# Two places instead of one for the code rows of a graph kernel's chunk loop

### What does this kernel compute?

```python
def _L0_gnn_ref(x, edge_index, W, b):
    ei = jnp.concatenate([edge_index, jnp.stack([self_idx, self_idx], axis=0)], axis=1)
    row, col = (ei[0], ei[1])
    h = jnp.einsum('nd,od->no', x, W) + b
    deg = jnp.zeros((num_nodes,), dtype=h.dtype).at[row].add(1.0)
    deg_inv_sqrt = deg ** (-0.5)
    norm = deg_inv_sqrt[row] * deg_inv_sqrt[col]
    msg = norm[:, None] * h[col]
    return jax.ops.segment_sum(msg, row, num_segments=num_nodes)

x = x + _L0_gnn_ref(_layernorm(x, axis=-1), edge_index, L0_gnn_W, L0_gnn_b)
```

### What was edited?

The loop's code rows get two places in `more_hot`, at elements 0 and 4096, and the parity of the turn chooses one. The addresses within the loop are now computed in registers. `more_used` starts at 2 instead of 1. The counts copied out of PSUM stay between the two places (elements 2048 to 3583). The ring chunks keep `count` and `edge`.

```diff
+MORE = 4096
...
-                hot.append(more_hot[:, 0:4 * HOT].rearrange("p (a n) -> p a n", a=4))
...
-                    pool.iota(iota[:, 0:LOW], [[1, LOW]], ...).then_inc(more_used, 1)
+                    pool.iota(iota[:, 0:LOW], [[1, LOW]], ...).then_inc(more_used, 2)
...
+                    def count_more(side):
+                        for a in range(4):
+                            code = more_hot[:, bass.ds(side + (a * HOT + LOW), P)]
+                            for c_, wd_, at in pieces(a):
+                                mm = pe.matmul(cnt[:, at:at + wd_], code, more_hot[:, bass.ds(side + (a * HOT + c_), wd_)],
+                                               start=False, stop=False, skip_group_check=True)
+                        return mm
...
                                     pe.wait_ge(more, turn_ + 1)
-                                    count(RING, False).then_inc(more_used, 1)
+                                    side = nc.s_assert_within(pe.snap((turn_ & 1) * MORE), 0, MORE, ...)
+                                    count_more(side).then_inc(more_used, 1)
...
+                    def edge_more(side, t, at):
+                        for a in range(4):
+                            k = bass.ds(at[a], 1)
+                            dve.tensor_scalar(more_hot[:, bass.ds(side + (a * HOT + LOW), P)], iota[:, 0:P], edges[:, 1, k], -float(P * (4 * t + a)), ALU.subtract, ALU.is_equal)
+                            ins = dve.tensor_scalar(more_hot[:, bass.ds(side + a * HOT, LOW)], iota[:, 0:LOW], edges[:, 0, k], None, ALU.is_equal)
+                        return ins
...
+                                    side = nc.s_assert_within(dve.snap((turn_ & 1) * MORE), 0, MORE, ...)
                                     dve.wait_ge(more_used, turn_ + 1)
-                                    edge(RING, t, at).then_inc(more, 1)
+                                    edge_more(side, t, at).then_inc(more, 1)
...
                             if s == 0:
-                                dve.wait_ge(more_used, 1)
+                                dve.wait_ge(more_used, 2)
```

More of the change, by code:

```diff
@@ L341, in _ @@
                     pool.iota(chunk_hi, [[1, CH]], base=1, channel_multiplier=0, allow_small_or_imprecise_dtypes=True).then_inc(numbers, 1)
-                    pool.iota(iota[:, 0:LOW], [[1, LOW]], base=0, channel_multiplier=0, allow_small_or_imprecise_dtypes=True).then_inc(more_used, 1)
+                    pool.iota(iota[:, 0:LOW], [[1, LOW]], base=0, channel_multiplier=0, allow_small_or_imprecise_dtypes=True).then_inc(more_used, 2)
                     pool.wait_ge(raw_ok, 1)
@@ L603, in _ @@
                                     pe.wait_ge(more, turn_ + 1)
-                                    count(RING, False).then_inc(more_used, 1)
+                                    side = nc.s_assert_within(pe.snap((turn_ & 1) * MORE), 0, MORE, skip_runtime_bounds_check_because="one of two places")
+                                    count_more(side).then_inc(more_used, 1)
                                 done = pe.snap(done + n)
@@ L863, in _ @@
                                           for a in range(4)]
+                                    side = nc.s_assert_within(dve.snap((turn_ & 1) * MORE), 0, MORE, skip_runtime_bounds_check_because="one of two places")
                                     dve.wait_ge(more_used, turn_ + 1)
-                                    edge(RING, t, at).then_inc(more, 1)
+                                    edge_more(side, t, at).then_inc(more, 1)
                                 done = dve.snap(done + n)
```

### Where does the old version spend its time?

The page is one execution under the profiler, slowest core; times in us unless marked ns, Lnnn a source line. Parts: engine busy times, 40 slices in busy tenths (PEclk is TensorE's granted clock), DMA queues, the critical chain, the costliest instruction groups (busy, mean ns, idle before and its releaser), DMA issues.

```text
span 1283.2 us, 18022 instructions
## 1 busy us (share of the span) xinstructions
PE 1196.7 (93%) x7204; PEld 638.2 (50%) x7204; DVE 669.2 (52%) x1342; ACT 427.2 (33%) x547; POOL 147.6 (12%) x235
## 2 busy tenths in 40 slices
PE   3899889998699999998899999999999999999994
PEld 2455445454466666664444555555444444444441
DVE  7877775887365555555663432231334443444343
ACT  4444444544454444443554112322112011111110
POOL 3000000143000000003521000000000121112100
PEclk9999999999799999999999999999999999999996
DMA  9600113154887777665641212321122200011001
GB/s 369 263 18 30 34 33 129 50 214 181 315 293 241 237 235 238 226 217 176 210 168 43 83 48 66 116 82 34 66 99 82 99 1 33 33 50 50 33 17 45
DMA packets 53225, 159.02 MB, mean 124 GB/s; under 512 B 6122, under 2 KB 6506, under 8 KB 53136
## 3 DMA queue, kind: packets, MB, share of 16 engines
q1 hardware_dynamic: 35760, 94.17, 21.0%
q0 software_dynamic: 9024, 33.56, 7.5%
q10 hardware_dynamic: 8352, 30.09, 6.8%
HBM read 109.68 MB, written 48.11 MB: 123 GB/s over the span
## 4 chain that ended last, share of the span: by engine, by line
PE 68%; DVE 2%; DMA 2%; issue 1%; ACT 1%; POOL 1%; DVEq 0%; ACTq 0%; SPq 0%
PE ps_t L1834 8%; PE ps_e L1331 8%; PE ps_t L1864 8%; PE ps_t L1816 8%; PE ps_e L1316 8%; PE ps_t L1789 7%; PE ps_t L1883 7%; PE ps_t L1826 7%; PE ps_t L1903 3%; PE ps_e L1299 2%; PE ps_t L1912 1%; PE ps_t L1776 1%; DMA BIG<-results,slot_i 0%; DMA BIG<-n 0%; PE ps_t L1873 0%
## 5 line engine op out<-in xcount | busy, mean ns | idle before, releaser
L1331 PE MATMUL ps_e<-BIG 128*128 128x512 f16 (+1 forms) x576 | 128.1, 380 | 0.0
L578 PE MATMUL ps_l<-BIG 128*128 128x512 f16 x480 | 114.2, 389 | 6.3 <-DVE BIG L731 3.9
L1364 DVE SCALAR_TENSOR_TENSOR BIG<-BIG 128x1024 f16<-128x1024 f32 x68 | 82.3, 1224 | 64.7 <-ACT BIG L1185 64.0
L1789 PE MATMUL ps_t<-BIG 128*128 128x512 f16 x480 | 108.6, 388 | 6.4 <-ACT BIG L1682 6.4
L1316 PE MATMUL ps_e<-BIG 128*128 128x336 f16 (+2 forms) x864 | 111.5, 291 | 1.5 <-ACT BIG L1190 0.8
L1864 PE MATMUL ps_t<-BIG,X 128*128 128x512 f16 x480 | 105.2, 380 | 0.0
L1834 PE MATMUL ps_t<-BIG,X 128*128 128x512 f16 x480 | 103.9, 380 | 0.0
L1816 PE MATMUL ps_t<-BIG 128*128 128x512 f16 (+2 forms) x576 | 103.1, 340 | 0.0
L1316 PEld LDWEIGHTS ps_e<-BIG 128*128 128x128 f16 x864 | 79.6, 98 | 33.2 <-ACT h L1197 1.1
L623 PE MATMUL ps_l<-BIG 128*128 128x512 f16 x400 | 88.4, 379 | 0.9 <-DVE BIG L896 0.9
L1331 PEld LDWEIGHTS ps_e<-BIG 128*128 128x128 f16 (+1 forms) x576 | 59.0, 104 | 59.0
(11 more groups left out here) (246 smaller groups left out, 1553.7 us busy)
## 6 DMA issues: line engine op xcount, KB each, us to landing
BIG<-w SPq DMA_DIRECT2D x60, 512.0 KB, 4.4
xs<-BIG SPq DMA_DIRECT2D x3, 3584.0 KB, 31.7
X<-x SPq DMA_DIRECT2D x18, 512.0 KB, 8.1
results<-BIG ACTq DMA_DIRECT2D x16, 512.0 KB, 4.6
stage_t<-s SPq DMA_DIRECT2D x32, 256.0 KB, 3.4
g_row<-xs ACTq DMA_DIRECT2D x14, 512.0 KB, 4.5
rows<-BIG SPq DMA_DIRECT2D x10, 512.0 KB, 2.6
xres<-X ACTq DMA_DIRECT2D x10, 512.0 KB, 4.0
```

The costliest lines, as they stand in the source:

```text
L578: mm = pe.matmul(h_ps[:, h, :], xT[:, j % 2, a, k, :], w[:, k, b, h * HALF:(h + 1) * HALF], start=bool(first and (j or i % 3 == 0)), stop= ...
L1331: mm = pe.matmul(y_ps(m)[:, h * HALF:(h + 1) * HALF], hT[:, a, k, at:at + n], w2s[:, k, b, h * HALF:(h + 1) * HALF], start=(k == 0 and a + ...
L1364: dve.scalar_tensor_tensor(lo_, src, WS, hi_, ALU.mult, ALU.subtract).then_inc(w_lo, 1)
L1789: mm = pe.matmul(ps[:, 4 + 2 * (j % 2) + h, :], XT[:, k, a, j * P:(j + 1) * P], halves[:, h, k, b, :], start=(k == 0 and a + b == 0), stop ...
```

### How long did it take before?

| what | value |
|---|---|
| time, median of 3 | 1288.11 us (1287.96 to 1288.36) |
| the profiled execution | 1284.92 us, span 1283.2 us |
| TensorE matmul busy | 1196.7 us (93%) |
| VectorE busy | 669.2 us (52%) |
| code operations on `more_hot`, 128 wide (L747) | 56, so 14 turns of the loop in ten tiles |
| tiles with two turns | 4; the other 6 have one |
| TensorE's waits for codes in `more_hot`, 35 to 206 us | 9.2 us in 5 waits, longest 2.1 us |
| TensorE's waits for codes in the ring, 35 to 206 us | 6.8 us in 8 waits, longest 0.9 us |
| TensorE matmul busy, 98 to 120 us | 22.00 of 22.00 us |
| TensorE matmul busy, 145 to 165 us | 16.92 of 20.00 us |

### What was predicted before the run?

The TensorE-VectorE hand-over was taken to bound the counting stage, mostly busy TensorE the rest. 1288.1 us less 17 us of waiting plus 5 us of register work gave 1276 us, range 1270.5 to 1285.

### Faster or slower?

The edit saved 1.1% of the run time.

The changed kernel took 1272.72 us in the median of 4 runs (1272.45 to 1273.27), beside 1288.03 us (1282.94 to 1288.36) for the kernel before: a ratio of 0.9888, 95% interval 0.9867 to 0.991. In a second series on another occasion it took 1272.60 us beside 1286.84 us, ratio 0.9895 (0.9877 to 0.9912).

The account below looks back on a forecast made before the run.

Parts of the forecast that it names:

- The 17 us that could go: Counting stage, four two-turn tiles: about 4.25 us of TensorE waiting in each can go, 17 us in all.
- The three waits that the forecast names for a tile: TensorE in a two-turn tile: 2.04 us for second-turn codes, 0.89 us for the ring code, 0.82 us for the next tile's first.
- The 5 us given back: Loop register additions: 1 us a two-turn tile on VectorE, a few tenths on TensorE, 4 to 6 us in all.
- One-turn tiles hide the added work: Tiles with one loop turn: VectorE has slack there and should hide the added register additions.
- The strongest way to the other side: Register work drains TensorE's queue in all 14 turns, 21 us at 1.5 us each, ending at 1292 us; chance of slower 0.08.
- The size by medians: Whole kernel: the counting-stage saving should reach the end, taking 1288.1 us to 1276 us.

### Why was the prediction right?

The forecast was 1276 us, from 17 us of waiting removed and 5 us given back; measured were 1272.7 us, within the range that was given.

**The main cause** is the overlap of the two engines in the four tiles whose loop has two turns. With one place, VectorE stood about 4.1 us in such a tile until TensorE had counted the first turn, and TensorE then waited 2.04 to 2.15 us for the second turn's codes and 0.9 us for the ring codes behind them. With two places these waits are gone but for 0.36 us in one tile, a two-turn tile takes 17.52 instead of 20.67 us, and the counting stage ends 12.4 us earlier: 10.5 us less idle time of TensorE, and 1.9 us less busy time, which goes with a clock that no longer falls behind the waits. With the second place and all its register work kept, but VectorE made to wait for the previous turn as before, the kernel took 1288.8 us, 16.2 us above the changed kernel, with the waits back and a lower clock behind each of them.

**The 17 us that could go** (four tiles at 4.25 us of waiting) were sized right. With VectorE's loop written out and its places constant, a two-turn tile took 16.41 us, 4.26 us less than before: 4 x 4.26 = 17.0 us. The three waits that the forecast names for a tile add up to 3.75 us only. The other 0.5 us is in how the trace draws a count: with nothing to wait for the next one starts 0.65 us after it, yet its six matmuls are shown 0.82 us long, so each of the three waits is shown 0.17 us too short.

**The 5 us given back** were right in sum. The product that follows the counting stage starts 5.7 us later in the changed kernel than with VectorE's loop written out (201.92 against 196.22 us), and 0.6 us of that is there before the first two-turn tile's loop, so 5.1 us are due to the four tiles. Their place and their cause were partly wrong. The forecast gave an estimate, worked out from no row, of 1 us a tile to register additions on VectorE and a few tenths to TensorE. All of it is VectorE's: in three of the four tiles it needs 5.92 instead of 4.70 us from the loop's first code to the last ring code, and 6.30 us in the first. TensorE feels it mostly as 0.80 to 1.11 us at the start of the next tile, the one of the three waits that stayed. Only 0.35 to 0.47 us a tile is shown to be work that the change added: from the second turn's first code to the end of the ring's codes VectorE took 3.32 to 3.43 us before and 3.78 or 3.79 us after. Another 0.2 to 0.3 us there was in the loop of the kernel before too, since with the loop written out it is 3.13 or 3.14 us. The last part, 0.57 to 0.76 us, is at the turn of the loop; what the kernel before spent there was hidden in VectorE's 4 us of standing, and how much of it is new no run shows. So the sum came out right with some luck.

With TensorE's loop written out too, the stage was not shorter (196.70 against 196.22 us). TensorE has the linear layer's 12 matmuls, 2.75 us, ahead of the loop, and its register work passes under them: one-turn tiles take 15.76 us with and without register addresses. The Trainium skill, "Perfetto Trace Analysis", section Sequencer Loop, says that the sequencer pushes engine instructions into a queue and starts executing control instructions in its own microcode. The trace agrees with that: 15.76 us either way. Where nothing covered it, with VectorE made to wait as before, the second turn's count started about 0.2 us later behind the last code, most likely for that work.

**One-turn tiles hide the added work**, as forecast: 15.76 us before and after.

**The strongest way to the other side**, TensorE's queue running dry in each of the 14 turns at 1.5 us, did not happen: the two turns' 12 matmuls run in 1.47 us with register addresses and with constant ones.

**The size by medians** is the term that was off: 12 us were forecast, 15.3 us measured, 14.2 us in the second series. The step that failed is taking the trace's 12 us off the median of 1288.1 us, though the profiled execution took only 1284.9 us. The two profiled executions differ by 12.1 us, and that is the forecast's sum. Seventeen runs of the kernel before spread from 1282.5 to 1289.9 us, six of the changed one from 1271.6 to 1273.8 us. Where the 2 to 3 us lie stays open. A lower TensorE clock in the two-turn tiles was tried as the cause: an execution with it in all four took 1284.1 us and ended the counting stage only 0.6 us later. Yet the longer of the seventeen runs are the ones with the lower mean clock (1287.9 us in the median at 0.969 to 0.973, 1285.2 us at 0.974 to 0.978), so a clock that is lower elsewhere, or for longer, is the nearest candidate and is not shown. Part of the spread lies behind the counting stage in any case: that time ran from 1067.0 to 1069.6 us over the eight profiled executions of all these kernels.

### What carries over to other kernels?

When two engines hand one buffer back and forth in a loop, look for both waits in the timeline: here VectorE's 4.07 us and TensorE's 2.04 us stood in the same turn, and a second place took away all but 0.5 to 0.7 us of the one and the whole of the other. Size the gain by comparing a tile that has the hand-over with one that has not (20.67 against 15.76 us), less the real work of the extra turn (0.65 us). Then ask which of the two engines has a queue of work ahead of the loop: the loop's register work cost nothing that shows on the one that had (TensorE), and 1.2 us a two-turn tile, 1.6 us in one, on the one that had not (VectorE).

### What did the runs show of the hardware?

The granted clock does not fall the same way in every execution of one program. Behind the same wait of 2.04 us, the six matmuls of a loop count took 0.83 us in the first profile of the kernel before and 1.29 us in its third; the mean granted clock of the 10 us around read 1.00 in the one and 0.83 in the other. The same six matmuls are shown 0.82 us long at a granted clock of 1.00 and up to 1.46 us long where it is lower. The Trainium skill, "TensorE: Matmul & The Clock Gate", Part 1, says that the gate knows only half rate and full rate, 1.2 and 2.4 GHz. By that a mean of 0.83 is the lower level for part of the stretch; the lengths of 0.82 and 1.46 us fit it, though their ratio is 1.8 and not 2.

The lower clock cost almost nothing there: the tile took 20.72 instead of 20.67 us, since the slower matmuls ran in time that TensorE would have waited for VectorE's codes. It did cost where the slow stretch outlasted the waits. With two places but VectorE's wait kept, the mean clock was 0.67 behind one wait of 2.89 us, the linear layer's 12 matmuls took 4.10 instead of 2.75 us, and the tile took 22.54 us; the next such tile, with 0.83, took 21.52 us.
